# Image loaded first, products in natural order, tap sums on GpSimd, code placed at fixed slots

### What is the reference?

```python
def _L0_conv_ref(x, weight):          # weight (256, 256*3*3)
    patches = jax.lax.conv_general_dilated_patches(x, filter_shape=(3, 3), window_strides=(1, 1), padding=((1, 1), (1, 1)))
    out = jnp.einsum('of,bfp->bop', weight, patches.reshape(B, F, Ho * Wo))

def _L1_conv_ref(x, qkv_w, proj_w, bn_gamma, bn_beta, bn_mean, bn_var):
    qkv = jnp.einsum('nchw,oc->nohw', xw, qkv_w)       # xw: windows of 4 x 4
    pooled = _avg_pool5(qkv)
    msq = jnp.concatenate([qkv, pooled], axis=1)
    # heads of 8: q = relu, k = relu, v with a column of ones
    kv = jnp.einsum('ngld,nglm->ngdm', k, v)
    out = jnp.einsum('ngld,ngdm->nglm', q, kv)
    out = out[..., :-1] / (out[..., -1:] + 1e-15)
    y = jnp.einsum('nchw,oc->nohw', out, proj_w)       # then batch norm with given statistics

x = x + _L0_conv_ref(_gn(x), L0_conv_weight)
x = x + _L1_conv_ref(_gn(x), L1_conv_qkv_w, ...)
```

### What was edited?

The first image is loaded ahead of the filters, in four transfers, and the filters in two (one for each half of the input channels). The statistics of the first image are taken as its parts land. GpSimd, no longer VectorE, sums the taps, and only when the first group norm's last step is done; the factor 0.5 goes into ScalarE's and VectorE's conversions, and the space for g0+g2 moves to the buffer of the queries. GpSimd clears the buffer ve. The products are taken in the order 0, 1, 2, 3, not 1, 2, 0, 3. From the second image on product (1, 2) writes another pair of PSUM banks, and the wait for the last tile's output stands ahead of product (2, 0). TensorE's code is set at given places of a block of fetched instructions: in the last image at the first tile, and in every image at the loop's start and at the first two tiles behind the loop. The padding that this takes is branched over.

```diff
--- before.py
+++ after.py
@@ -21,7 +21,8 @@
 
 
 
-PRODUCTS = (1, 2, 0, 3)
+PRODUCTS = (0, 1, 2, 3)
+TAP_SCALE = (1.0, 0.5, 0.5, 1.0)
 PARTS = ((0, 0), (0, 1), (1, 0))
 PAIRS = W // 2
 CONV_H = 14
@@ -47,6 +48,7 @@
 TILES = -(-WINDOWS // NWIN)
 CHUNKS = 7
 CHUNK = HW // CHUNKS
+FIRST_PARTS = ((0, 4), (4, CHUNKS))
 DIM = 8
 G = 2 * C // P
 QUADS = P // 32
@@ -93,6 +95,8 @@
         return (BANK_O, BANK_Q)[mt]
     if (c, kk) == (1, 0):
         return (BANK_KV, BANK_Q)[mt]
+    if (c, kk) == (1, 2):
+        return BANK_O + mt
     return BANK_C[kk % 2][mt]
 
 
@@ -118,7 +122,9 @@
 STATS_AT = {(1 + (i + 1) // 4, (i + 1) % 4): i for i in range(CHUNKS)}
 LOOPED = TILES - 5
 FIRST_LOOPED = 1
-LEAD_SLOT = 152
+
+
+SLOT_LEAD, SLOT_FIRST, SLOT_LOOP, SLOT_OUT = 152, 80, 92, (80, 56)
 
 
 def gn0_of(img):
@@ -191,20 +197,21 @@
         ps = ctx.enter_context(nc.psum_tensor("ps", [P, 8, 512], F32))
 
 
-        xp_flat = xp[:].rearrange("p k y x -> p (k y x)")
         kvm_flat = kvm[:].rearrange("p h r c -> p (h r c)")
         wkv_raw = kvm_flat[:, 0:KT * 2 * C].rearrange("p (k o) -> p k o", k=KT)
         poolm_raw = kvm_flat[0:TT, KT * 2 * C:KT * 2 * C + TT]
         wspace = xs[:, 1].rearrange("p k n -> p (k n)")
         wraw = wspace[:, 0:TAPS * TAPS_K].rearrange("p (a x o) -> p a x o", x=TAPS, o=C)
         wsum = wspace[:, TAPS * TAPS_K:(TAPS + 1) * TAPS_K].rearrange("p (a o) -> p a o", o=C)
-        wouter = xp_flat[:, 0:TAPS_K].rearrange("p (a o) -> p a o", o=C)
+        wouter = qs[:].rearrange("p m e n -> p (m e n)")[:, 0:TAPS_K].rearrange("p (a o) -> p a o", o=C)
         wprod = (wraw[:, :, 0, :], wsum, wraw[:, :, 1, :], wraw[:, :, 2, :])
 
 
+        x_first_loaded = [[sem(f"x_first_loaded{kt}{i}") for i in range(len(FIRST_PARTS))] for kt in range(KT)]
         x_loaded = sem("x_loaded")
         x_tail_loaded = sem("x_tail_loaded")
         w_loaded = sem("w_loaded")
+        w_rest_loaded = sem("w_rest_loaded")
         gav_loaded = sem("gav_loaded")
         bn_loaded = sem("bn_loaded")
         c_loaded = sem("c_loaded")
@@ -289,10 +296,13 @@
                                  xs_row(b, mt, row)).then_inc(stored, DMA)
 
             sp.dma_start(bnp[:], bn).then_inc(bn_loaded, DMA)
-            sp.dma_start(wspace[:, 0:TAPS * TAPS_K], w_conv).then_inc(w_loaded, DMA)
+            for kt in range(KT):
+                for i, (lo, hi) in enumerate(FIRST_PARTS):
+                    sp.dma_start(xs[:, 0, kt, lo * CHUNK:hi * CHUNK],
+                                 x[0, kt * P:(kt + 1) * P, lo * CHUNK:hi * CHUNK]).then_inc(x_first_loaded[kt][i], DMA)
+            sp.dma_start(wraw[:, 0:TAPS], w_conv[:, 0:1]).then_inc(w_loaded, DMA)
             sp.dma_start(gav[:], gavg).then_inc(gav_loaded, DMA)
-            load_x(0, 0)
-            load_x(0, 1)
+            sp.dma_start(wraw[:, TAPS:KT * TAPS], w_conv[:, 1:2]).then_inc(w_rest_loaded, DMA)
             for dst, src in ((wq[:], w_q), (wkv_raw, w_kv), (poolm_raw, pool_m), (idn[:], ident), (hm[:], hmask),
                              (vwin[:], vinit[:, NWIN, 0, 0:NWIN])):
                 sp.dma_start(dst, src).then_inc(c_loaded, DMA)
@@ -301,8 +311,6 @@
                 sp.dma_start(wp[32 * g:32 * g + 32], w_proj[:, g, :].rearrange("(q i) o -> i q o", q=QUADS)).then_inc(c_loaded, DMA)
 
             sp.wait_ge(c_loaded, CONSTS * DMA)
-            sp.wait_ge(x_loaded, KT * DMA)
-            sp.wait_ge(x_tail_loaded, KT * DMA)
             sp.wait_ge(w_ready, len(PRODUCTS))
             load_x(1, 0)
             load_x(1, 1)
@@ -320,6 +328,9 @@
             def keep_warm(n, bank=BANK_IDLE):
                 for _ in range(n):
                     nc.tensor.matmul(ps[:, bank, :], wkv[:, 0, 0, 0:P], wkv[:, 0, 0, :], start=True, stop=True)
+
+            def at_slot(offset):
+                pe.addr_align(bass.FETCH_BLOCK_INSTRUCTIONS, offset=offset, max_nops=0)
 
             def product(v, mt):
 
@@ -501,12 +512,17 @@
                 keys_values(t0 + 3, 0)
                 if b + 1 < B:
                     pe.wait_ge(conv_added, 2 * v + 3)
+                else:
+                    at_slot(SLOT_FIRST)
                 for s in range(FIRST_LOOPED):
                     tile(t0 + s, s % 2, s, v)
+                at_slot(SLOT_LOOP)
                 with pe.Fori(0, LOOPED // 2) as i:
                     for e in range(2):
                         tile(t0 + i * 2 + (FIRST_LOOPED + e), (FIRST_LOOPED + e) % 2)
                 for s in range(FIRST_LOOPED + LOOPED, TILES):
+                    if s - FIRST_LOOPED - LOOPED < len(SLOT_OUT):
+                        at_slot(SLOT_OUT[s - FIRST_LOOPED - LOOPED])
                     tile(t0 + s, s % 2, s, v)
 
             def last_tile(b):
@@ -536,8 +552,9 @@
                         if b >= 1 and (c, kk) == (1, 1):
                             product(v, 1)
                             last_tile(b - 1)
+                            continue
+                        if b >= 1 and (c, kk) == (2, 0):
                             pe.wait_ge(y_ready, b * TILES + 1)
-                            continue
                         product(v, 0)
                         if b + 1 < B and (c, kk) == (CONV_CHUNKS - 1, 1):
                             group_sum(gn0_of(b + 1), 1)
@@ -559,7 +576,7 @@
                 pooled(b * TILES + 1)
                 product(v + 2, 1)
                 second_tile(b)
-                pe.addr_align(bass.FETCH_BLOCK_INSTRUCTIONS, offset=LEAD_SLOT, max_nops=0)
+                at_slot(SLOT_LEAD)
                 product(v + 3, 0)
                 pooled(b * TILES + 2)
                 pe.wait_ge(conv_added, 2 * (v + 3) + 4)
@@ -599,6 +616,12 @@
                 act.wait_ge(gn_var, n + 1)
                 nc.scalar.activation(dev[:, 3, :], dev[:, 2, :], ACT.Sqrt).then_inc(root_ready, 1)
 
+            def taps_high(k, kt):
+
+                a = slice(kt * TAPS, (kt + 1) * TAPS)
+                nc.scalar.activation(wc[:, 0, k, a], wprod[k][:, a], ACT.Copy,
+                                     scale=TAP_SCALE[k]).then_inc(w_high, 1)
+
             def split(v):
                 act.wait_ge(d_ready, v + 1)
                 if v >= 2:
@@ -715,13 +738,20 @@
             nc.scalar.activation(bnt[:, 1, :], bnt[:, 0, :], ACT.Sqrt).then_inc(bn_ready, 1)
 
             act.wait_ge(w_loaded, DMA)
-            for n, k in enumerate((0, 3, 1, 2)):
-                if n >= 2:
-                    act.wait_ge(w_step, n + 2)
-                nc.scalar.copy(wc[:, 0, k], wprod[k]).then_inc(w_high, 1)
+            taps_high(0, 0)
+            taps_high(3, 0)
             root(0)
-            for v in range(2):
-                split(v)
+            act.wait_ge(w_rest_loaded, DMA)
+            taps_high(0, 1)
+            taps_high(3, 1)
+            split(0)
+            split(1)
+            act.wait_ge(w_step, 4)
+            taps_high(1, 0)
+            taps_high(1, 1)
+            act.wait_ge(w_step, 6)
+            taps_high(2, 0)
+            taps_high(2, 1)
             act.wait_ge(c_loaded, CONSTS * DMA)
             nc.scalar.copy(wkv[:, 0], wkv_raw).then_inc(att_w_high, 1)
 
@@ -873,9 +903,9 @@
                         add_product(v, 1)
                         if at in STATS_AT:
                             if STATS_AT[at] == 0:
-                                dve.wait_ge(x_loaded, (b + 2) * (KT * DMA))
+                                dve.wait_ge(x_loaded, (b + 1) * (KT * DMA))
                             if STATS_AT[at] == CHUNKS - 1:
-                                dve.wait_ge(x_tail_loaded, (b + 2) * (KT * DMA))
+                                dve.wait_ge(x_tail_loaded, (b + 1) * (KT * DMA))
                             stats_x(b + 1, STATS_AT[at])
 
             def first_chunk(b):
@@ -1001,7 +1031,6 @@
                         normalize_tile(b, s + 4)
                         tile_low(b, s + 4)
 
-            nc.vector.memset(ve[:], 0.0).then_inc(set_up, 1)
             for q in range(QUADS):
                 nc.vector.memset(qmask[32 * q:32 * q + 32, q % 2:q % 2 + 1], 1.0)
                 nc.vector.memset(qmask[32 * q:32 * q + 32, 1 - q % 2:2 - q % 2], 0.0)
@@ -1033,38 +1062,32 @@
             for k in range(4):
                 nc.vector.memset(dev[:, k, :], 0.0).then_inc(conv_added, 1)
 
-            def w_do(n, ins):
-                ins.then_inc(w_step, 1)
-                dve.wait_ge(w_step, n)
-
-            g0, gsum, g1, g2 = wprod
-            dve.wait_ge(w_loaded, DMA)
-            w_do(1, nc.vector.tensor_tensor(wouter, g0, g2, ALU.add))
-            w_do(2, nc.vector.tensor_tensor(gsum, wouter, g1, ALU.add))
-            w_do(3, nc.vector.tensor_scalar(gsum, gsum, 0.5, None, ALU.mult))
-            w_do(4, nc.vector.tensor_tensor(g1, wouter, g1, ALU.subtract))
-            w_do(5, nc.vector.tensor_scalar(g1, g1, 0.5, None, ALU.mult))
-
-            def taps_low(k):
-                dve.wait_ge(w_high, len(PRODUCTS))
```

(53 more changed lines are left out.)

### What did one profiled run look like?

How to read it: one execution, slowest core, us unless ns; L and a number is a source line. 1 busy time by engine, 2 the same in 40 slices (tenths; PEclk the granted TensorE clock), 3 DMA queues, 4 the chain that set the end, 5 groups by cost and what they waited for, 6 DMA issues and landing times.

```text
span 2484.5 us, 112358 instructions
## 1 busy us (share of the span) xinstructions
PE 2391.6 (96%) x49576; PEld 2159.6 (87%) x49576; DVE 1977.9 (80%) x3608; ACT 1282.2 (52%) x3352; POOL 1173.8 (47%) x2364
## 2 busy tenths in 40 slices
PE   4999999999999999999999999999999999998998
PEld 4998889888898888988889888998889988897887
DVE  8888868888588886888868888688886888765885
ACT  2137751477414774167731677226771277613775
POOL 0027760377503774057730677206771167612776
PEclk9999999999999999999999999999999999999999
DMA  4000010000100002000010000100001000000000
GB/s 166 1 2 16 15 61 16 2 15 19 61 12 2 19 15 72 1 6 15 19 69 1 6 19 15 69 1 9 15 20 64 1 9 19 20 9 1 16 15 24
DMA packets 38962, 58.24 MB, mean 23 GB/s; under 512 B 4688, under 2 KB 36304, under 8 KB 36560
## 3 DMA queue, kind: packets, MB, share of 16 engines
q1 hardware_dynamic: 38736, 55.27, 6.3%
HBM read 29.57 MB, written 25.69 MB: 22 GB/s over the span
## 4 chain that ended last, share of the span: by engine, by line
PE 89%; DVE 5%; issue 3%; ACT 2%; DMA 0%; POOL 0%; SPq 0%; POOLq 0%; DVEq 0%
PE ps L337 31%; PE ps L408 15%; PE ps L356 10%; PE ps L397 9%; PE ps L363 8%; PE ps L383 8%; PE ps L372 4%; PE ps L417 3%; ACT ve L624 1%; DVE kvm L966 1%; DVE xh L926 1%; ACT kv_part L619 0%; DVE qs L977 0%; DVE kv_part L939 0%; PE ps L322 0%
## 5 line engine op out<-in xcount | busy, mean ns | idle before, releaser
L337 PE MATMUL ps<-dp,wc 128*128 128x392 f32 x4608 | 840.9, 341 | 7.6 <-ACT yb L658 5.6
L337 PEld LDWEIGHTS ps<-dp,wc 128*128 128x128 f32 x4608 | 815.3, 188 | 13.5 <-ACT yb L658 6.5
L1155 POOL TENSOR_TENSOR ve<-vpraw,vmask 128x1024 f32<-128x1024 f32 x200 | 392.7, 1964 | 390.1 <-ACT vpraw L635 390.1
L408 PEld LDWEIGHTS ps<-at,wp 128*128 128x128 f32 x3200 | 375.8, 192 | 51.3 <-DVE kvm L966 48.3
L926 DVE TENSOR_SCALAR xh<-xs,gn 128x128 f32<-128x128 f32 (+3 forms) x560 | 419.1, 800 | 1.6 <-PE ps L363 1.3
L408 PE MATMUL ps<-at,wp 128*128 128x128 f32 (+1 forms) x3200 | 405.7, 280 | 1.0 <-ACT yb L658 1.0
L1126 POOL TENSOR_TENSOR qm<-qraw 128x64 f32<-128x64 f32 x200 | 59.5, 298 | 726.2 <-ACT qraw L642 725.7
L606 ACT CAST dp<-dt 128x896 fp32r<-128x896 f32 x128 | 121.1, 946 | 470.9 <-PE ps L337 381.1
L356 PE MATMUL ps<-wkv,xt 128*128 128x512 f32 x1200 | 324.8, 406 | 1.6 <-issue 1.6
L624 ACT ACTIVATE ve<-ps,vmask 128x256 f32<-128x256 f32 x800 | 314.8, 491 | 0.0
L397 PEld LDWEIGHTS ps<-kvm,qs 64*32 64x32 f32 x25088 | 232.7, 105 | 81.0 <-issue 79.2
(11 more groups left out here) (87 smaller groups left out, 2902.1 us busy)
## 6 DMA issues: line engine op xcount, KB each, us to landing
out<-xs SPq DMA_DIRECT2D x224, 112.0 KB, 1.8
xs<-x SPq DMA_DIRECT2D x16, 1344.0 KB, 8.8
xs<-x SPq DMA_DIRECT2D x16, 224.0 KB, 2.7
xs<-w_conv SPq DMA_DIRECT2D x1, 2304.0 KB, 8.4
kvm<-w_kv SPq DMA_DIRECT2D x1, 512.0 KB, 14.4
wp<-w_proj SPq DMA_DIRECT2D x4, 128.0 KB, 8.0
wq<-w_q SPq DMA_DIRECT2D x1, 256.0 KB, 13.9
gav<-gavg SPq DMA_DIRECT2D x1, 64.0 KB, 8.1
```

What stands on the lines that cost most here:

```text
L337: last = nc.tensor.matmul(ps[:, conv_bank(v, mt), 0:CONV_N], wc[:, part_w, k, kt * TAPS + dy, mt * P:(mt + 1) * P], dp[:, kk % 2, part_d, ...
L408: last = nc.tensor.matmul(ps[:, BANK_A + mt, Y0:Y0 + n], wp[:, q, mt * P:(mt + 1) * P], at[:, q, e, 0:n], start=(q == 0), stop=(q == QUADS ...
L1155: nc.gpsimd.tensor_tensor(ve[:, t % 2, :, 1].rearrange("p e (n m) -> p e n m", m=DIM + 1)[:, :, :, 0:DIM], vpraw[:].rearrange("p (n m) -> ...
```

### How fast was the old version?

| what | value |
|---|---|
| median of 3 runs | 2493.22 us (2487.62 to 2496.8) |
| profiled execution, its own time | 2486.28 us |
| its span | 2484.5 us |
| granted TensorE clock, mean | 0.996 |
| PE busy | 2391.6 us (96%) |
| DVE busy | 1977.9 us (80%) |
| ACT busy | 1282.2 us (52%) |
| POOL busy | 1173.8 us (47%) |
| PE L337 (convolution matmuls) busy | 840.9 us |

### What was expected?

TensorE was taken as busy for nearly the whole span, so only its later start or standing still counts. Start, banks and placement gave 2493 - 8 - 5.6 - 11 = about 2468 us, order 0, range 2450 to 2486.

### Faster or slower?

New time over old: 0.9833, so faster.

| what | before | after |
|---|---|---|
| median | 2493.21 us (2487.62 to 2496.8, 4 runs) | 2451.64 us (2449.51 to 2451.88, 4 runs) |
| ratio, 95% interval | | 0.9833 [0.9814, 0.9852] |
| profiled execution: time, span | 2486.28, 2484.5 us | 2451.88, 2450.1 us |
| PE busy | 2391.6 us | 2388.8 us |
| granted TensorE clock, mean | 0.996 | 0.996 |

The kernel is faster by 1.7%, 41.6 us by the medians. The two profiled executions differ by 34.4 us in their spans; the rest is the scatter of the kernel before, whose 28 timed runs in this study lie between 2474.61 and 2496.8 us. The traces can account for 34.4 us.

The account below looks back on a forecast made before the run.

Parts of the forecast that it names:

- the placement's: TensorE's keys-values matmuls, first two tiles behind the loop: new code places remove a little under half of 25 us, 11 us.
- The banks: Image boundaries: new bank for product (1, 2) lets TensorE continue while the last tile's output is read; 5.6 us gained.
- The start: First image: loaded first, statistics end near 15 us, 13 us earlier; about 5 us return as a wait, 8 us gained.
- The order: Convolution products: one VectorE add per output half moves from step 0 of a chunk to step 2; sum unchanged, 0 us.
- The strongest rival: Loop head's new place: a gap per iteration, 80 times 0.5 us, ending near 2520 us; slower by over 0.5% given 0.06.

### Why was the prediction right, and where its terms were wrong?

The forecast was 2468 us, 25 us faster, in a range of 2450 to 2486; measured were 2451.64 us, 41.6 us faster. The direction and the main mechanism were right. The sizes of three of the four terms were not: one was far too small, two were too favourable, and in part they cancelled. With the placement's real size and the other terms as forecast, the sum would have been about 2444 us, below the range. That the time fell inside it, 1.6 us from its edge, is in part luck.

**The main cause is the placement of TensorE's code.** With the four placements alone the kernel took 2452.41 us, 0.9868 of the kernel before, and its profiled span is that of the whole change to a tenth of a us; with everything but the placements it took 2475.8 us, 0.9967. TensorE's waits with no visible cause in the two attention groups (keys-values and attend) fell from 36.4 to 5.9 us with the placements alone, and were 32.1 us when the placements were taken out of the kernel after. The prediction read the gaps of 1.77 and 1.37 us in the first two tiles behind the loop as a lack of instructions. These runs bear that out: they changed the position of the code and the padding that is branched over, and 24.0 us of gaps in these two tiles became about 2.

The Trainium skill, in "Runtime: NRT & Kernel Launch", section "Instruction fetch mechanics", says that the sequencer loads code in blocks of 256 instructions, in sequence, and that a taken branch to a block which isn't at hand stops execution until it is fetched. The traces agree in that the gaps stand behind a loop and move or vanish with the code's position. But they stand in straight code, 149 and 174 matmuls into the two tiles, and not at the branch. Which block was missing is not in any trace here.

**The mis-sized term is the placement's.** It was set at 11 us, "a little under half" of 25 us. The traces give 30.5 us of waits and 5 us of busy time. Three things were short. There was no ground in the rows for halving. The 25 us left out the gaps in the attend group, 7.6 us in all. And a group that a gap cuts in two also counts as busy for longer: 1.63 us for 64 keys-values matmuls where a whole group takes 1.23 to 1.25, which over the 17 gaps accounts for the 5 us.

**The banks, 5.6 us, were right.** The prediction had TensorE's wait for the last tile's output go when one product writes another pair of banks. With the banks and the later wait alone that wait is gone, nothing replaces it, and the time falls by 5 to 17 us.

**The start, 8 us, missed.** The prediction had the statistics end near 15 us, and they did, with the aggregate at 14.17 instead of 28.04; it then let 5 us come back. 10.5 came back: the second product, behind which TensorE runs without a gap, starts at 43.26 instead of 46.62. Some 4.4 of these remain when the sums are made small: the first product's low part now stands behind the statistics, as the prediction had it, and VectorE waits for the next product's converted taps. The other 6.1 are new. The failed step is the cost of GpSimd's tap sums. They were taken as 1.5 us each and as a mere wait, but VectorE did not wait for them, and beside them its operations with two inputs in SBUF took 2.4 to 2.7 us instead of 1.0 to 1.1; the sums themselves took 1.8 to 2.7. With the sums cut to 8 of 256 channels the second product started at 37.12, 6.1 us earlier. The Trainium skill, in "SBUF — State Buffer", section "Who interferes with whom", says that a VectorE instruction with two SBUF inputs contends with a GpSimd instruction that reads SBUF, and one with a single input, outside VectorE's two-port modes, does not. This case agrees: the fill with one tensor input took 2.06 us with and without the full sums. The last 2.7 us went to the clock. TensorE stood idle for 6.0 us ahead of the second product, and the granted clock behind it was 0.50, the 1.2 GHz level, for about 5 us; before, the idle there was 2.0 us and the clock stayed at 1.00. So 3.4 us became 0.6 us.

**The order, 0 us, was wrong.** The prediction counted nothing for taking the products in the order 0, 1, 2, 3, as the sum of VectorE's work is unchanged. But one product's second add now stands ahead of the low part of keys and values at each boundary between images. That part was just in time before and is now 0.4 us late. With placements and order and nothing else the waits on it were 9.2 us, against 6.7 with the placements alone, and the kernel took 0.9888 of the kernel before, against 0.9868. The 2.5 us of waits are shown; the rest of the difference, about 5 us in all, is within the noise of the two ratios.

**Why the whole change is no faster than its placements.** Their spans are both 2450.1 us. Against the placements alone, the whole change waits 5.6 us less for the last tile's output and has its first convolution stretch done 1.3 us sooner. It also waits 2.7 us more on the low part of keys and values, and 4.7 us more with no visible cause in the two attention groups (10.6 against 5.9; a second trace of the same kernel had 9.7). What makes these last waits larger was not tested.

**The strongest rival did not come.** A gap in each iteration of the loop would have cost 40 us. The loop's tiles keep their pace: in the last full iterations two tiles take 15.3 us before and after.

### What carries over to other kernels?

Where TensorE runs short matmuls in straight code behind a hardware loop, look in its timeline for a group cut in two by a wait for nothing, add what the cut group takes longer than a whole one, and try the code's position before its content. Cost an engine swap by what the two engines share: elementwise sums on GpSimd are not free for VectorE when its work beside them reads two SBUF tensors (1.09 us became 2.36 to 2.71 here). When work is only reordered on an engine that isn't the bottleneck, look for the consumer that was just in time.

### What was not expected of the hardware?

- Taking work away from the front can be paid with the clock. In the kernel after (two traces), without its placements, and with the small sums, TensorE was idle for 4.6 to 6.0 us in front of the long convolution stretch; the granted clock behind it was 0.50 for about 5 us, and the 432 matmuls took 78.9 to 79.8 us against 77.04.
- With about 2 us of idle there the kernels differ. The kernel before (2.04 us) and the placements alone (2.01 us) kept 1.00 and took 77.0 us; the banks alone (2.05 us) and placements with order (2.06 us) had 0.50 for two to three us and took 78.6 us. These two had also stood idle for 0.4 and 0.5 us ahead of the first product. Whether that makes the difference was not tested.
- The kernel before scatters widely: its 28 runs lie within 22 us (three sets of 4, 17 and 7 runs, each within 9, 21 and 11), against 5 us for four of the placements alone and 7 us for eight of the kernel after. That the gaps are the reason is not shown: without its placements the kernel after has them too, and its ten runs lie within 9 us.
- GpSimd's first two sums of 768 elements took 1.8 us each and the other four 2.5 to 2.7. The second of the fast ones ran for 1.4 us beside a VectorE operation with two tensor inputs, so that alone does not make a sum slow here, and no run has the full sums without VectorE's work beside them.
